# Three attention stages: scratch ordered by place in the head, six loads a stage, value products of four heads side by side, maxima six heads ahead

## The chip, the cores and the metric

The program runs on all 8 cores of one Trainium2 chip. Each core computes half of the tokens of one of four batches at the very end, but runs the layers before that for its whole batch of 512 tokens by itself; there is no traffic between cores. The time is device microseconds of the slowest core, median over runs: 1480.03 us for the kernel before (three runs, 1476.24 to 1481.38).

## The reference

A chain of four layers of small models, each with an attention (or recurrent) part and a mixture of experts, on a residual stream of 4 x 512 tokens of 128 channels. Only the two layers with softmax attention are touched:

```python
# layer 0: 16 heads of 16, causal
q, k, v, gate, y = split(layer_norm(x) @ W_in.T + b_in)
q = q * exp(-2 * log_scale) / sqrt(16)            # per head
k = (1 - sm) * k + sm * shift(k, 1)               # sm = sigmoid(smear_factor), per head
s = q @ k.T + cumsum(sigmoid(y))[key]             # plus causal mask
o = softmax(s) @ v ; out = (o * silu(gate)) @ W_out.T
# layer 1: 16 heads of 8, not causal
c = softmax(q @ k.T / sqrt(8)) @ v @ Wo + bo
# a second attention with queries from c over two sets of 256 past tokens,
# a softmax of its own for each set, the two results averaged with a gate
```

Queries and keys are float32. Their product is made in bf16 to nearly float32's precision: each number is split into three bf16 parts (high, middle, low), and six products of parts are summed in one matmul of 6 x head-size rows.

## The kernel before, in words

The program is a sequence of scopes with a barrier between them. Those touched are `l0_project` (l0p), `attention` named l0a, `l1_project` (l1p), `attention` named l1a, `l1_between` (l1m) and `attention` named l1r. All order is written out by hand: each engine's list of instructions is fixed, and semaphores tie the lists together.

**Projection and scratch.** l0p, l1p and l1m make queries and keys with the channels on the partitions, split them into three bf16 parts (line 318 to 376, class `Split`, lines 1125 to 1164), and write them to scratch in HBM, one DMA a part, with 1 KB (512 tokens) a channel. Channels stand head by head: channel = head x head-size + place in the head.

**Loads.** `attention` needs the place in the head on the partitions and the head along the free axis: QS and KS are [6 x head-size + 3 or 6, 16 heads, 512]. Six DMAs on SP's queue fill QS (line 496) and six on ScalarE's fill KS (line 658), one for each of the six pairs of parts. Each writes head-size partitions (16 in l0a, 8 in L1), and each of its runs is the 1 KB of one channel. l0a's three rows of positions follow on SP's queue (line 501); rows of ones are filled first in l0a and after the queries in L1 (lines 482, 483). TensorE waits for all of the loads (lines 585, 586).

**Prologue.** `rows(h)` makes the scores of a head with queries on the partitions, four matmuls of up to 512 keys into two PSUM banks in turn; VectorE's `maxima` reduces each to a maximum per query. The first eight heads (two units of four) run so, with nothing else beside.

**Maxima.** For each unit of four heads POOL multiplies the maxima by -0.5, TensorE transposes them (`turn`), ScalarE doubles and splits them into parts with VectorE (`negate`, `middle`, `rest`, `low`), and SP puts the parts into rows of QS by DMA (line 515).

**Loop.** For each head, TensorE makes the scores again with keys on the partitions and the negated maximum as further rows (`weigh`, two groups of two banks), ScalarE takes the exponential into PT (`exps`), and TensorE multiplies PT by the values of the head, which POOL has staged in VS padded to 32 columns (`values`, fp32, so each product is two matmul records). The result of head j of a group goes to the strip of 32 PSUM partitions j of bank 6. The products of one head follow each other; in l1r the two past sets use two strips. Between them TensorE makes the `rows` of the head eight ahead. In L1 `keep_clock` puts matmuls of no use (keepers): eight at the head of each unit, three a head with rows, two without; l0a has none. After a group of heads (four, in l1r two) ScalarE copies bank 6 (`take`), TensorE turns it (`turn_out`), and VectorE divides by the sum (`norm`).

What counts for the order: `values(h - 1)` stands behind `weigh(h)` on TensorE; PT and VS hold two heads.

## Time and profile before

| | |
|---|---|
| median of three timed runs | 1480.03 us (1476.24 to 1481.38) |
| profiled execution | 1483.85 us |
| its span, core 7 (slowest) | 1482.0 us |
| spans of the eight cores | 1463.3 to 1482.0 us |
| busy: PE / ACT / DVE / POOL | 80% / 37% / 36% / 13% of the span |
| stages on core 7: l0a | loads from 67, compute 97.5 to 183 |
| l1a | loads from 260, compute 287.7 to 418 |
| l1r | loads from 434, compute 463 to 579 |
| recurrence, from about 600 to the end | not touched |

Times are microseconds from the first instruction of the core, durations of single instructions are in ns where a row says so. PE is TensorE's matmuls, PEld its weight loads, DVE VectorE, ACT ScalarE, POOL GpSimd, SPq and ACTq the queues of SyncE and ScalarE. PEclk is the granted TensorE clock: 1.00 is 2.4 GHz and 0.50 is 1.2 GHz. A matmul's record is longer than the distance to the next one, since they are pipelined. In a row of a timeline, "x8" means eight instructions merged, with the time from the first start to the last end. The names before `<-` are what is written, those behind it what is read.

### The profile page before, as it was taken

To read this page: it belongs to the slowest core of one execution; us is meant where nothing else is said; L and a number is where in the kernel's file an instruction comes from. 1 tells how busy PE (TensorE), PEld (TensorE's weight loads), DVE (VectorE), ACT (ScalarE), POOL (GpSimd) and SP (SyncE) were. 2 spreads that over 40 slices of the span, in tenths; PEclk is the share of its full clock that TensorE was granted. 3 is DMA by queue.
4 is the path that set the end of the run, shared out by engine and by line. 5 is a ranking of instruction groups with operands and counts; after the bars stand their busy time and mean duration, and the time that the engine had idled before them with its cause. 6 is when DMAs were issued, how large, how long until landed. Compare 5 with 4: busy or idle time off the path is not lost. (4 is left out here: it accounts for less than half of the span.)

```text
span 1482.0 us, 18171 instructions; the slowest of 8 cores (1463.3 to 1482.0 us)
## 1 busy us (share of the span) xinstructions
PE 1185.4 (80%) x6128; PEld 622.2 (42%) x6128; DVE 530.4 (36%) x1758; ACT 547.8 (37%) x2266; POOL 197.9 (13%) x596
## 2 busy tenths in 40 slices
PE   3329943189934997649999999999999999998863
PEld 3104421022210222315555566666666666665543
DVE  0425164253004431641111243444444344444434
ACT  0303312023410243303444555555555455553421
POOL 0000041000000000310000011122222122222331
PEclk8657965579965598759999999999999999999996
DMA  9350002300012000000000000000000000000001
GB/s 233 90 68 2 1 8 65 46 1 1 1 29 37 2 2 4 5 15 1 1 1 1 1 1 1 1 1 1 1 1 1 1 1 1 1 1 1 1 1 49
DMA packets 31908, 25.19 MB, mean 17 GB/s; under 512 B 5782, under 2 KB 30377, under 8 KB 31547
## 3 DMA queue, kind: packets, MB, share of 16 engines
q1 hardware_dynamic: 28542, 20.79, 6.3%
q10 hardware_dynamic: 3264, 3.15, 1.7%
q8 instruction: 51, 0.84, 0.2%
q14 instruction: 51, 0.42, 0.1%
HBM read 19.92 MB, written 3.72 MB: 16 GB/s over the span
## 5 line engine op out<-in xcount | busy, mean ns | idle before, releaser
L1801 PE MATMUL ps<-rnn_busy,ident_bf 128*128 128x512 bf16 x1470 | 408.2, 380 | 0.0
L2005 ACT ACTIVATE rnn_act<-ps 64x1 f32<-64x1 f32 x1024 | 167.5, 164 | 299.8 <-PE ps L1911 283.5
L2231 DVE SCALAR_TENSOR_TENSOR rnn_history<-rnn_act,tail_sign 128x1 f32<-128x1 f32 x512 | 112.5, 220 | 433.6 <-ACT rnn_act L2007 433.5
L1912 PE MATMUL ps<-rnn_history,rnn_wh 128*128 128x1 f32 x1024 | 195.8, 261 | 0.0
L1911 PEld LDWEIGHTS ps<-rnn_history,rnn_wh 128*64 128x64 f32 x1024 | 97.8, 134 | 202.4 <-DVE rnn_history L2231 175.1
L1801 PEld LDWEIGHTS ps<-rnn_busy,ident_bf 128*128 128x128 bf16 x1470 | 154.1, 120 | 66.1 <-issue 4.6
L1912 PEld LDWEIGHTS ps<-rnn_history,rnn_wh 128*128 128x128 f32 x1024 | 152.2, 188 | 7.6
L1911 PE MATMUL ps<-rnn_history,rnn_wh 128*64 128x1 f32 x1024 | 141.4, 207 | 0.9 <-DVE rnn_history L2231 0.9
L2007 ACT ACTIVATE rnn_act<-ps 128x1 f32<-128x1 f32 x512 | 87.7, 171 | 12.3
L715 DVE TENSOR_REDUCE l1a_mx<-ps 128x1 f32<-128x512 f32 x64 | 41.7, 687 | 64.8 <-PE ps L533 63.6
L533 PE MATMUL ps<-l1r_KS,l1r_QS 48*128 48x512 bf16 x64 | 32.5, 538 | 38.1 <-DMA l1r_QS<-scratch_rqk 35.1
L533 PE MATMUL ps<-l0a_KS,l0a_QS 99*128 99x128 bf16 (+1 forms) x64 | 23.8, 398 | 48.7 <-DMA l0a_KS<-scratch_pos 44.7
L713 DVE TENSOR_REDUCE l1r_mx<-ps 128x2 f32<-128x512 f32 x64 | 41.8, 688 | 58.1 <-PE ps L533 56.9
L533 PE MATMUL ps<-l1a_KS,l1a_QS 48*128 48x512 bf16 x64 | 29.9, 493 | 39.9 <-DMA l1a_QS<-scratch_qk 36.8
L571 PE MATMUL ps<-l1a_PT,l1a_VS 128*32 128x512 f32 x128 | 56.1, 595 | 0.0
L2108 DVE SCALAR_TENSOR_TENSOR rnn_cv<-rnn_taps,tail_cols,rnn_cv 128x128 f32<-128x128 f32 x192 | 55.5, 343 | 1.2 <-ACT rnn_cv L1933 1.1
L631 ACT ACTIVATE l1a_PT<-ps 128x1024 f32<-128x1024 f32 x32 | 31.9, 1023 | 49.5 <-PE ps L553 49.0
L715 DVE TENSOR_REDUCE l0a_mx<-ps 128x1 f32<-128x128 f32 (+1 forms) x64 | 29.8, 488 | 56.8 <-PE ps L535 56.6
L631 ACT ACTIVATE l1r_PT<-ps 128x1024 f32<-128x1024 f32 x32 | 31.9, 1023 | 36.6 <-PE ps L553 36.3
L1872 PE MATMUL ps<-tri,rnn_da 128*128 128x128 f32 x256 | 43.5, 290 | 0.0
L1926 ACT ACTIVATE rnn_L<-ps,rnn_neg_sum 128x128 f32<-128x128 f32 x128 | 38.6, 367 | 5.8 <-PE ps L1872 5.8
L1882 PE MATMUL ps<-rnn_dtx,rnn_M 128*128 128x32 f32 x256 | 38.0, 273 | 1.2 <-DVE rnn_M L2099 1.2
(495 smaller groups left out, 1514.9 us busy)
## 6 DMA issues: line engine op xcount, KB each, us to landing
ex_w_in<-in_L_ffn_w_in SPq DMA_DIRECT2D x4, 512.0 KB, 6.4
ex_w_out<-in_moe_w_outT SPq DMA_DIRECT2D x4, 512.0 KB, 8.2
tail_w_in<-in_L_attn_W_in SPq DMA_DIRECT2D x1, 1552.0 KB, 10.5
scratch_qk<-l0p_parts SPq DMA_DIRECT2D x3, 512.0 KB, 2.9
l0a_KS<-scratch_qk ACTq DMA_DIRECT2D x6, 256.0 KB
l0a_QS<-scratch_qk SPq DMA_DIRECT2D x6, 256.0 KB
w_routed<-in_moe_wT SPq DMA_DIRECT2D x1, 1024.0 KB, 8.2
moe_w_gu<-in_moe_gate_upT SPq DMA_DIRECT2D x1, 1024.0 KB
```

The lines of the kernel that those rows point to most:

```text
L533: m = pe.matmul(out, QS[0:RA, h, q * P:(q + 1) * P], KS[0:RA, h, k0:k0 + kn], start=True, stop=not masked)
L571: mm = pe.matmul(core.ps[r:r + 32, 6, q0:q0 + qn], VS[:, par, kt, :], PT[:, par, off:off + qn], start=lead, stop=tail, skip_group_check=True)
L631: a.activation(PT[:, par, at:at + cols].rearrange("p (s n) -> p s n", s=2), core.ps[:, 2 + slot:4 + slot, :], ACT.Exp).then_inc(weighed, 1)
L715: v.tensor_reduce(mx[:, 0, h % UNIT, q:q + 1], src, AX.X, ALU.max).then_inc(row_max, 1)
L1801: pe.matmul(idle_ps, core.ident_bf[:], busy[:], start=True, stop=True)
L1872: m = pe.matmul(decay_ps[:, bank, place * P:(place + 1) * P], da[:, h:h + 1].broadcast_to([P, P]), core.tri[:], start=False, stop=True, sk ...
L1911: pe.matmul(gates[:, k:k + 1], wh[:, 1, 0:RNN_H], history[:, k:k + 1], start=False, stop=True, skip_group_check=True).then_inc(gate_summed, 1)
L1912: pe.matmul(ff[:, k:k + 1], wh[:, 0, :], history[:, k:k + 1], start=False, stop=True, skip_group_check=True).then_inc(summed, 1)
L2005: a.activation(act[hf * RNN_H:(hf + 1) * RNN_H, k % 2, 1:2], gates[:, k:k + 1], ACT.Tanh).then_inc(bent_s, 1)
L2007: a.activation(act[:, k % 2, 0:1], ff[:, k:k + 1], ACT.Tanh).then_inc(bent_s, 1)
L2108: m = v.scalar_tensor_tensor(out=cv[:, j, :], in0=taps[:, l, j, k:k + P], scalar=w.cols[:, l, 1 + j * M_CONV + k:2 + j * M_CONV + k], in1= ...
L2231: v.scalar_tensor_tensor(out=history[:, k + 1:k + 2], in0=act[:, k % 2, 1:2], scalar=w.sign[:], in1=act[:, k % 2, 0:1], op0=ALU.add, op1=A ...
```

## The change

**Scratch.** The weights of queries and keys are permuted on the host so that channels stand place by place (channel = place x 16 + head). The scratch tensors become [side (query, key), part, channel, token], with the parts in the order middle, high, low, so that two neighbouring parts are contiguous. The six pairs of parts are then three runs of two. Each load takes two parts: 32 partitions in l0a, 16 in L1, and 16 KB contiguous for a partition, in HBM and in SBUF; three DMAs for QS and three for KS. l0p stores with two DMAs a part instead of one. l1p's second job (keys of the past tokens) no longer makes and stores an unused query half.

**Attention.** `rows` and `maxima` run six heads ahead (LEAD) instead of eight. The keepers go, but for one before each score matmul of heads 4 and 5 in the prologue, now in l0a too. POOL negates and splits the maxima with queries on the partitions; TensorE turns all parts in one bf16 matmul, and ScalarE copies them once. `values` runs over a whole group of heads when all of its exponentials are there: one block of products with each head for one key tile, over four strips, spread as a block a head over the next group's heads. PT and VS hold two groups of heads.

```diff
-QUERY_PART = (0, 0, 1, 1, 0, 2)
-KEY_PART = (0, 1, 0, 1, 2, 0)
+PLACE_OF_PART = (1, 0, 2)
+QUERY_RUNS = (0, 0, 1)
+KEY_RUNS = (0, 1, 0)
+RUN = 2
+LEAD = 6
...
-                for part, place in enumerate(QUERY_PART):
-                    sp.dma_start(QS[part * DH:(part + 1) * DH, :, :], scr["qk"][0, place, 0:HEADS * DH].rearrange("(h e) t -> e h t", e=DH)).then_inc(loaded_q, 16)
+                for n, place in enumerate(QUERY_RUNS):
+                    sp.dma_start(QS[n * RUN * DH:(n + 1) * RUN * DH, :, :], scr["qk"][0, 0, place:place + RUN].rearrange("a (e h) t -> (a e) h t", e=DH)).then_inc(loaded_q, 16)
...
+                def turn(u, outs):
+                    pe.wait_ge(mx_split, u + 1)
+                    if outs > 0:
+                        pe.wait_ge(normed, outs)
+                    pe.matmul(core.ps[0:PARTS * MXR, 7, 0:P], msplit[:].rearrange("p j n -> p (j n)"), core.ident_bf[:], start=True, stop=True).then_inc(turned, 1)
...
+                def values(m, part):
+                    if part == 0:
+                        if m > 0:
+                            pe.wait_ge(taken, m)
+                        pe.wait_ge(staged, U * (m + 1))
+                        pe.wait_ge(weighed, 2 * U * (m + 1))
+                    for j in range(U):
+                        for k in range(SETS):
+                            kt = ROUNDS * k + part
+                            off, q0, qn = places[kt]
+                            r = 32 * (j * SETS + k)
+                            held = (m * U + j) % HELD
+                            mm = pe.matmul(core.ps[r:r + 32, 6, q0:q0 + qn], VS[:, held, kt, :], PT[:, held, off:off + qn], start=(part == 0), stop=(part == ROUNDS - 1), skip_group_check=True)
+                    if part == ROUNDS - 1:
+                        mm.then_inc(valued, 1)
...
+                for h in range(LEAD):
+                    rows(h, keepers=1 if h >= UNIT else 0)
+                    if h == UNIT:
+                        turn(0, 0)
...
+                turns, outs = 1, 0
+                for h in range(HEADS):
+                    ahead = h + LEAD
+                    if h % UNIT == 0:
+                        pe.wait_ge(maxima_in, 16 * PARTS * SETS * (h // UNIT + 1))
+                    if ahead < HEADS:
+                        rows(ahead, (0, 1))
+                    weigh(h, 0)
+                    if ahead < HEADS:
+                        rows(ahead, (2, 3))
+                    if ahead % UNIT == 0 and ahead <= HEADS:
+                        turn(turns, outs)
+                        turns += 1
+                    weigh(h, 1)
+                    if h >= U:
+                        values(h // U - 1, h % U)
+                    if h % U == 0 and h >= 2 * U:
+                        turn_out(outs, turns)
+                        outs += 1
+                for part in range(ROUNDS):
+                    values(GROUPS - 1, part)
+                for m in range(outs, GROUPS):
+                    turn_out(m, turns)
...
+                def keep_maxima(u):
+                    a.wait_ge(turned, u + 1)
+                    if u > 0:
+                        a.wait_ge(maxima_in, 16 * PARTS * SETS * u)
+                    a.activation(mparts[:], core.ps[0:PARTS * MXR, 7, 0:P], ACT.Copy).then_inc(mx_kept, 1)
...
+                def split_maxima(u):
+                    g.wait_ge(row_max, (u + 1) * (UNIT * NR))
+                    if u > 0:
+                        g.wait_ge(turned, u)
+                        g.wait_ge(mx_split, u)
+                    flat = mx[:, u % 2].rearrange("p k h q -> p (k h q)")
+                    g.tensor_scalar(mxs[:], flat, -1.0, None, ALU.mult).then_inc(mx_taken, 1)
+                    g.wait_ge(mx_taken, u + 1)
+                    own(g.tensor_copy(msplit[:, 0], mxs[:]))
+                    own(g.tensor_tensor(mrest[:], mxs[:], msplit[:, 0], ALU.subtract))
+                    own(g.tensor_copy(msplit[:, 1], mrest[:]))
+                    g.tensor_tensor(msplit[:, 2], mrest[:], msplit[:, 1], ALU.subtract).then_inc(mx_split, 1)
...
-                for c in range(2):
-
-                    a.activation(sp_.src[:, b % 2, c], core.ps[:, 5, :], ACT.Identity, bias=cols[:, 2:3]).then_inc(filled, 1)
+                a.activation(sp_.src[:, b % 2, 1], core.ps[:, 5, :], ACT.Identity, bias=cols[:, 2:3]).then_inc(filled, 1)
```

In l1a and l0a a group is four heads (U = 4) with four key tiles (ROUNDS = 4); in l1r it is two heads of two sets (U = 2, SETS = 2) with two key tiles of each set (ROUNDS = 2).

## Rows read from the trace of the kernel before

**Rows 1.** Cores view: two slowest cores, span and mean granted clock.

```profile
core 5: 1473.9 us, clock 0.872
core 7: 1482.0 us, clock 0.867
```

**Rows 2.** Stages of core 7: stretch, length, busy by engine, PEclk, DMA share, GB/s.

```profile
67.00:97.50 30.50, 0.00 (x0) 0.01 (x1) 0.00 (x0) 1.49 (x2) 0.71 (x2) 0.50 0.87 111
260.00:287.70 27.70, 0.00 (x0) 0.02 (x1) 0.00 (x0) 0.20 (x1) 0.74 (x2) 0.50 0.50 60
434.00:463.00 29.00, 0.12 (x1) 0.13 (x2) 0.41 (x1) 0.20 (x1) 0.75 (x2) 0.50 0.50 60
97.50:121.00 23.50, 17.71 (x77) 6.41 (x78) 16.14 (x36) 1.46 (x5) 0.79 (x4) 0.50 0.01 1
121.00:183.00 62.00, 60.67 (x330) 28.14 (x327) 17.08 (x43) 24.94 (x43) 3.86 (x16) 0.94 0.01 2
287.70:316.30 28.60, 23.23 (x44) 4.55 (x45) 20.84 (x34) 1.46 (x5) 0.74 (x4) 0.50 0.01 2
316.30:417.50 101.20, 100.38 (x306) 26.13 (x305) 23.87 (x44) 36.12 (x43) 3.48 (x16) 1.00 0.00 1
463.00:491.00 28.00, 22.59 (x42) 4.39 (x41) 20.87 (x34) 1.46 (x5) 0.79 (x4) 0.50 0.04 6
491.00:514.00 23.00, 23.00 (x50) 4.09 (x48) 8.40 (x14) 6.45 (x7) 0.22 (x1) 0.50 0.01 1
514.00:578.00 64.00, 63.31 (x272) 18.24 (x271) 19.23 (x45) 32.06 (x40) 3.31 (x15) 1.00 0.01 1
1455.60:1462.40 6.80, 0.00 (x1) 0.01 (x1) 0.47 (x2) 1.28 (x1) 0.00 (x0) 0.50 0.73 245
```

**Rows 3.** Line 533 view: idle before the score matmuls, by what ended it.

```profile
  DMA l1a_QS<-scratch_qk: 36.8, 1
```

**Rows 4.** DMA issues: queue, count, size of each.

```profile
l0a_QS<-scratch_qk SPq DMA_DIRECT2D x6, 256.0 KB
l1a_QS<-scratch_qk SPq DMA_DIRECT2D x6, 128.0 KB
```

**Rows 5.** Timeline of l1p: start, length, engine, line, tile, shape, count.

```profile
250.89 1.25 ACT L1232 ACTIVATE l1p_split_src<-ps,l1p_cols 128x512 f32<-128x512 f32 x2
255.68 1.22 DVE L1153 TENSOR_TENSOR l1p_split_parts<-l1p_split_src,l1p_split_parts 128x1024 bf16<-128x1024 f32 x1 [1.19 <-ACT l1p_split_parts L1145]
```

**Rows 6.** Timeline, l1a's loop.

```profile
322.27 3.62 PE L571 MATMUL ps<-l1a_PT,l1a_VS 128*32 128x512 f32 x8
335.38 3.62 PE L571 MATMUL ps<-l1a_PT,l1a_VS 128*32 128x512 f32 x8
339.05 2.11 PE L522 MATMUL ps<-l1a_busy,ident_bf 128*128 128x512 bf16 x9
```

**Rows 7.** Timeline, l1r's loop.

```profile
534.81 1.92 PE L571 MATMUL ps<-l1r_PT,l1r_VS 128*32 128x512 f32 x8
```

**Rows 8.** Timeline, l1a's last two heads, matmuls and weight loads.

```profile
410.86 5.37 PE L571 MATMUL ps<-l1a_PT,l1a_VS 128*32 128x512 f32 x16
412.60 0.14 PEld L571 LDWEIGHTS ps<-l1a_PT,l1a_VS 128*32 128x32 f32 x3 [0.32 <-issue]
```

**Rows 9.** Groups by line, 463 to 582: count, busy, mean ns, idle before.

```profile
L713 DVE TENSOR_REDUCE l1r_mx<-ps 128x2 f32<-128x512 f32 x64 | 41.8, 688 | 58.1 <-PE ps L533 56.9
L631 ACT ACTIVATE l1r_PT<-ps 128x1024 f32<-128x1024 f32 x32 | 31.9, 1023 | 36.6 <-PE ps L553 36.3
L691 POOL TENSOR_TENSOR l1r_mxs<-l1r_mx,half_neg 128x32 f32<-128x32 f32 x4 | 1.0, 239 | 59.2 <-DVE l1r_mx L713 59.2
```

**Rows 10.** Tile l1r_QS: DMA issue ns min/median/max, and time to landing.

```profile
L515 SPq DMA_DIRECT2D l1r_QS<-l1r_mparts x24: 503/574/1155, 481.7 to 551.8; - x24
DMA to landing us min/median/max: 1.7/1.7/2.7
```

**Rows 11.** Timeline, l0a's loop.

```profile
139.14 2.34 PE L571 MATMUL ps<-l0a_PT,l0a_VS 128*32 128x512 f32 x8
```

More of the change, by code:

```diff
@@ L427 @@
 UNITS = HEADS // UNIT
+LEAD = 6
 def attention(core, name, plan, scr, V, O):
-    KEEP, BURST = (0, 0) if name == "l0a" else (1, 8)
     DH = plan.dh
@@ L556, in weigh, with turn_out @@
                     m.then_inc(scored, 1)
[L558 to L574 removed]
+                places = {}
+                for g, group in enumerate(plan.cols):
+                    for slot, col, kt, q0, qn, _ in group:
+                        places[kt] = (plan.exps[g][2] + (slot - plan.exps[g][0]) * BANK + col, q0, qn)
+                def values(m, part):
[13 more added lines that the diff above has]
+                        mm.then_inc(valued, 1)
+                def turn_out(m, turns):
                     pe.wait_ge(taken, m + 1)
[L577 removed]
+                    pe.wait_ge(mx_kept, turns)
                     if m > 0:
@@ L588, in _ @@
                     pe.wait_ge(filled, 32)
-                for h in range(2 * UNIT):
+                for h in range(LEAD):
+                    rows(h, keepers=1 if h >= UNIT else 0)
                     if h == UNIT:
                         turn(0, 0)
-                    rows(h)
-                pe.wait_ge(negated, 1)
                 pe.wait_ge(filled, 32)
@@ L596, in _ @@
                     pe.wait_ge(sets_written, 16 * SETS * PARTS)
-                for u in range(UNITS):
-                    more = u + 1 < UNITS
-                    if more:
-                        turn(u + 1, max(G * u - 1, 0))
-                    pe.wait_ge(row_max, NR * min(UNIT * (u + 2), HEADS))
-                    keep_clock(core.ps[:, row_banks[0], :], BURST)
-                    pe.wait_ge(maxima_in, 16 * PARTS * SETS * (u + 1))
-                    for j in range(UNIT):
-                        h = UNIT * u + j
-                        m = h // U
-                        ahead = h + 2 * UNIT
-                        for k, which in enumerate(((0, 1), (2, 3))):
-                            if ahead < HEADS:
-                                rows(ahead, which[:1] if k else which, KEEP)
-                            weigh(h, k)
-                        if ahead < HEADS:
-                            rows(ahead, (3,))
-                        if h % U == 1 and h > 1:
-                            turn_out(m - 1, u + 2 if more else u + 1)
-                        if h > 0:
-                            values((h - 1) % U, (h - 1) % 2, h - 1, (h - 1) // U)
@@ L635, in take @@
                 def take(m):
-                    a.wait_ge(valued, U * m + U)
+                    a.wait_ge(valued, m + 1)
                     if m > 0:
```

223 lines of the change are left out of this document (91 added, 132 removed).

## The prediction

> **What bounds the kernel now.** I read the cores first: the slowest core is 7 with 1482.0 us, core 5 follows with 1473.9 [rows 1]. The profiled execution took 1483.85 us, so 1.85 lie around the span; the median of the three timed runs is 1480.03, 3.8 less. Then the table by stage [rows 2]. The change touches three attention stages of layers 0 and 1, each a load stretch and a compute stretch. In the load stretches (67 to 97.5, 260 to 287.7, 434 to 463) TensorE does nothing while the DMA queues move 111, 60 and 60 GB/s; the waits name the loads as what the first score matmul stands for [rows 3]. That is some 87 us with every engine idle. In the compute stretches TensorE is 100.38 of 101.20 us busy in l1a's loop, 60.67 of 62.00 in l0a's; VectorE is at 24 and 17. So loops are bound by TensorE, prologues (97.5 to 121, 287.7 to 316.3, 463 to 491) by the alternation of score matmul and maximum, at a granted clock of 0.50 (1.2 GHz).
>
> **Change 1, the loads.** Before, one DMA writes 16 partitions (256 KB) in l0a and 8 partitions (128 KB) in L1, in 1 KB runs; six of each per side [rows 4]. The rate goes with the partitions: 111 GB/s at 16, 60 at 8 [rows 2]. The bytes are 3.1 MB in l0a (27 us at that rate, the rest of 30.5 is issue and the three position rows behind them) and 1.57 MB in each L1 stage (25 us). After, a DMA writes 32 and 16 partitions in runs of 16 KB. L1 then has the shape l0a has now: 1.57 MB at 111 is 14, or at twice 60 it is 13: 12.5 us less in each. For 32 partitions no row exists; bounds are no gain, and the 245 GB/s of 128-partition weight loads (last line of [rows 2]) with 13 us. I take a doubling again, 13.5 us, as the two known steps lie on a line: 13 less. The position rows still follow the queries on SP's queue. Sum: 38 us less (0 to 44). Behind the loads nothing else is late: the fill of ones and l1r's set rows are issued behind them, but only the loop needs them, 18 us later.
> The Trainium skill (SBUF — State Buffer, Door 1: the DMA port swizzle) says that DMA bandwidth goes by how many of 16 SBUF ports the partitions reach, four partitions to a port: 8 partitions reach two, 16 four, 32 eight. By its figure of about 27 GB/s a port l0a's load would run at some 218 GB/s, 14.5 us, an estimate, 1 us over mine.
>
> **Change 2, the writes to scratch.** l0p issues six DMAs for three; the last pair follows the low part and is over before the position row, so nothing. l1p's second job drops one of two 0.63 us fills on ScalarE and halves four passes (two of ScalarE, two of VectorE, 1.23 us for the last) that stand in a chain: 0.6 + 4 x 0.5 = 2.5 us less [rows 5].
>
> **Change 3, value products side by side.** A head's products are 8 matmuls (two per fp32 product). In l1a all go to one strip of 32 columns and start every 0.43 us: 3.62 us [rows 6]. In l1r two strips are used, and the same 8 take 1.92 [rows 7]: strips really run together. After, every block of 8 goes over four strips, two on each. Bounds: 0.9 (all four together) and 1.85 (no more than two). Where l1a's heads 14 and 15 meet (16 matmuls in 5.37 us, not 7.2), the second strip's weights go in, three loads in one stretch at 412.60, when (412.60 - 410.86)/0.43 = 4 of the first strip's eight have started [rows 8]: TensorE looks some four matmuls ahead (or the strip waited for head 15's exponentials, and it looks further). With that reach strips 0 to 2 start at once and strip 3 one step later, 3 steps of 0.43 instead of 8: I take 1.3 us.
> The Trainium skill (TensorEngine Tiling (Array Packing), Theoretical Speedup) gives up to 4x for 32 columns. With 4x the block would be 0.9 us and the whole 20 us lower than my sum, as an estimate; the trace shows 1.9x for two strips.
>
> **Change 4, the loop.** At 2.4 GHz a bf16 matmul of 512 columns costs 0.215 us (nine keepers: (2.11 - 0.39)/8 [rows 6]), a maximum 0.69, an exponential of 1024 columns 1.02 [rows 9]. l1a, a head with scores ahead: from the end of the second maximum TensorE does the fourth score (0.26), the second weigh pair (0.43), the values (1.3), the next first score, which reaches VectorE 0.44 later, and two maxima follow (1.38): 3.8, with turn_out 4.0. VectorE needs 2.75 of it. Today's period is 6.55 ((335.38 - 322.27)/2 [rows 6]).
> l1a: prologue of six heads: four at 2.9 (8 heads and the turn are 28.6 - 3.9 of keepers now), two with keepers where TensorE at 1.2 GHz is the longer, 8 x 0.43 = 3.4 each; the turn comes after head 4, at 14; copy, three issues of 0.57 and 1.7 to landing [rows 10] end at 18. POOL's five operations in place of one (0.24 each [rows 9], bounds 1.2 to 2) hide behind head 4, and without that cover would cost 1.5. Loop: four heads without values, bound by VectorE, 2.76 each; six at 4.0; six without scores, where TensorE (0.86 + 1.3 + turn) passes ScalarE's 2.07: 2.4 each; last group 7.7. Sum 18 + 35 + 14.4 + 7.7, with 1 for the second unit's maxima, which arrive only just in time: 76 to 77 against 129.8: 53 less. The keepers that go are in this.
> l1r: prologue 19.5 (six maxima DMAs at 0.57); two heads at 2.76; eight at 3.8 plus half a turn_out of 0.6 and of VectorE's longer norm, 4.35; six at 2.6; end 5.5: 81, with stalls 83 against 115: 32 less.
> l0a: prologue 17.5; four heads at 2.1, six at 2.6 (TensorE: scores 0.75, weigh 0.75, values 2.34 now [rows 11], 0.8 after, turn 0.15), six at 1.9, end 5.5, and 2 of waits for maxima, whose head lead fell from eight to six: 60 against 85: 25 less.
> SP's queue carries only the maxima in the loops, so nothing stands behind its new waits. If ScalarE reaches keep_maxima early it waits for the turn with the next exponential behind it; in these periods it has 1.5 us of slack, in l0a less.
>
> **The clock.** The loop loses its keepers, and scores use only 48 rows of the array. In l1r on core 7 the clock stayed at 0.50 from 491 to 514 although TensorE was busy for all 23.00 us, 50 matmuls; it was 1.00 afterwards [rows 2]. So dense work alone does not raise it at once. The eight keepers at one go before l1a's loop were followed by 1.00; now eight stand among eight scores. Once up, it stayed up in l1a's loop with values on a quarter of the array. I expect it to rise when the first four-strip values come: some heads at twice the TensorE cost, 6 in l1a, 4.5 in l1r, 1.5 in l0a: 12 us (0 to 75, below).
>
> **Sum.** 38 + 2.5 + 53 + 32 + 25 - 12 = 138.5 less than 1483.85 is 1345.4; less 3.8 for the median: **1342 us**.
>
> **Rivals.**
> (a) The L1 loops stay at 1.2 GHz. For: 491 to 514. Against: every stretch with values reached 1.00 in the end. l1a: four heads +0.7, six at 6.2, six at 4.6, end +6: 35 more; l1r likewise 40 more. 1342 + 75 - 12: 1405.
> (b) Strips no more than two at a time. For: the trace has only two. Against: nothing in it limits to two. Blocks of 1.85: l1a +8, l0a +5, l1r +7: 1362. The other way, all four together, 1322.
> (c) The loads do not gain, because each engine's 16 KB runs into one partition are slow or HBM is. Against: 111 against 60. 1380.
> (d) Slower than before: the scratch is now contiguous over the whole DMA, and if that puts a DMA on one engine instead of all, an engine gives 245/(16 x 0.73) = 21 GB/s [rows 2]: 150 us in l0a and 75 in each L1 stage, 223 more than now: 1342 + 38 + 223 = 1603. It decides when 6.3 MB take over 100 us more than today's 77, below 36 GB/s. Against: the weight loads, contiguous too, reach 245 GB/s.
>
> **How the numbers follow.** Forecast 0.62; (a) 0.16; (b) 0.13; (c) 0.06; (d) 0.03. The range takes in the early clock and four strips together (1342 - 12 - 20, and 2 of the loads) and reaches (a): 1308 to 1408. Faster by over 0.3% (what a measurement of this kernel can tell from no change) in all but (d) and a little for a mishap not seen: 0.96, within 0.01, slower 0.03.
>
> **What would show it.** Load stretches of 17, 15 and 16 us, at 200 and 110 GB/s; blocks of 8 value matmuls in 1.3 us (0.9: four together; 1.9: two); a head in l1a every 4.0 us, with VectorE near 0.7 busy; granted clock at 1.00 within two blocks of values. It is wrong if the three compute stretches together are not about 220 us, or if the gain lies elsewhere than in loads (27%) and loops.

## The result, and the profile after

The changed kernel takes 1382.6 us (median of four runs, 1375.9 to 1385.6) where the kernel before takes 1480.7 on the same chip: a ratio of 0.9333 with a 95% interval of 0.9289 to 0.9378, 98 us less. Here and below a time is the median of all executions of a kernel, and a ratio leaves out the profiled execution and those in which cores ran markedly slower. The forecast was 1342, so a good two thirds of the expected gain came. The profiled execution took 1384.99 us. Three of its cores, cores view (compare [rows 1]):

```profile
core 2: 1383.0 us, clock 0.842
core 3: 1382.6 us, clock 0.835
core 5: 1366.8 us, clock 0.850
```

And of its page the busy times, and the granted clock over the span in 40 slices:

```profile
PE 1094.6 (79%) x5916; PEld 596.8 (43%) x6008; DVE 523.6 (38%) x1734; ACT 538.6 (39%) x2241; POOL 208.1 (15%) x644
PEclk9659865556558775788999999999999999999986
```

Core 2 is the one that is read below. TensorE is busy for 1094.6 us of 1383.0, 79% of the span (80% before). The row PEclk already points at what is missing: a long run of fives and sixes in the slices where the attention stages of layer 1 lie (from the seventh on). The mean clock of every core is 0.835 to 0.851, where the two cores of [rows 1] had 0.867 and 0.872. The kernel does less, and TensorE does it at a lower clock. The table by stage says where (start to end, length, busy time of each engine, PEclk, DMA share, GB/s; the loads first, as in [rows 2]):

```profile
70.00:95.70 25.70, 0.00 (x0) 0.02 (x1) 0.00 (x0) 1.49 (x2) 1.42 (x2) 0.50 0.64 132
231.00:248.50 17.50, 0.00 (x0) 0.03 (x1) 0.00 (x0) 0.20 (x1) 1.42 (x2) 0.50 0.79 96
360.00:376.40 16.40, 0.03 (x1) 0.06 (x2) 0.41 (x1) 0.20 (x1) 0.00 (x0) 0.50 0.87 103
95.70:112.00 16.30, 12.79 (x59) 4.97 (x61) 11.40 (x24) 0.27 (x1) 1.47 (x7) 0.64 0.01 2
112.00:158.00 46.00, 38.14 (x355) 19.41 (x352) 19.74 (x46) 23.49 (x39) 5.92 (x29) 0.96 0.01 2
248.50:269.00 20.50, 18.26 (x33) 3.39 (x34) 15.58 (x24) 0.27 (x1) 1.39 (x7) 0.50 0.01 1
269.00:343.00 74.00, 70.81 (x250) 16.83 (x250) 28.16 (x49) 35.18 (x39) 5.53 (x29) 0.59 0.01 1
376.40:396.00 19.60, 17.38 (x32) 3.21 (x33) 15.19 (x23) 0.27 (x1) 1.51 (x7) 0.50 0.08 10
396.00:464.00 68.00, 60.79 (x268) 16.32 (x267) 31.73 (x65) 37.17 (x43) 6.00 (x29) 0.79 0.01 2
```

l1a's loop is the striking row. Before, it ran 101.20 us at a clock of 1.00 [rows 2]; now it runs 74.00 at 0.59, and TensorE is busy for 70.81 of them. It hardly waits, it is slow. l0a's loop, with blocks of the same four strips and no keepers either, is the opposite: TensorE is busy for 38.14 of 46.00 us only, and the clock is 0.96. The clock records of the eight cores say the same more sharply: in l1a the clock rises only 81 to 96 us after the stage's first score, in stages of 93 to 99.5 us; in l1r it rises after 45 to 81 of 87 to 97 us; in l0a after 12 to 15 of 61 to 62.

The value products themselves do what the change says, better than forecast. Timeline of TensorE, l1a, core 2, at a granted clock of 0.50 (start, length, what, count; compare [rows 6]):

```profile
284.58 1.06 PE L537 MATMUL ps<-l1a_KS,l1a_QS 48*128 48x512 bf16 x2
285.44 1.06 PE L555 MATMUL ps<-l1a_QS,l1a_KS 51*128 51x512 bf16 x2
286.42 1.93 PE L578 MATMUL ps<-l1a_PT,l1a_VS 128*32 128x512 f32 x8
291.81 1.93 PE L578 MATMUL ps<-l1a_PT,l1a_VS 128*32 128x512 f32 x8
...
314.74 1.93 PE L578 MATMUL ps<-l1a_PT,l1a_VS 128*32 128x512 f32 x8
```

A block of eight takes 1.93 us at half the clock; before, it took 3.62 at the full one. Two blocks lie 291.81 - 286.42 = 5.39 us apart, and between them scores and `weigh` follow each other with no idle time. The sixth block starts at 314.74; over these five heads, one with a turn_out, a head takes (314.74 - 286.42)/5 = 5.7 us.

A ledger on core 2 against the terms of the forecast (which has its stage lengths on core 7 of before, and the 12 us for the clock in a sum of their own):

| part | forecast | core 2 after | over |
|---|---|---|---|
| first score of l0a | 97.5 - 13 = 84.5 | 95.7 | 11.2 |
| l0a, compute | 60 | 62.0 | 2.0 |
| l0a's end to l1a's first score | 105.2 - 15 = 90.2 | 90.8 | 0.6 |
| l1a, compute | 76.8 | 93.3 | 16.5 |
| l1a's end to l1r's first score | 45.5 - 12.5 = 33.0 | 34.6 | 1.6 |
| l1r, compute | 83.4 | 86.7 | 3.3 |
| behind l1r (not touched) | 903.6 | 919.9 | 16.3 |
| set aside for the clock | 12 | | -12 |
| sum | 1343.5 | 1383.0 | 39.5 |

The first row is two things: the load itself is 25.4 us where 17.5 were forecast, and it starts at 70.3 us instead of 66.9. In the mean of eight cores the start moved by 1.3 us only (68.2 to 69.5).

The forecast named its own sign of being wrong: three compute stretches that are together not about 220 us. They are 62.0 + 93.3 + 86.7 = 242.0 on core 2, and 249 in the mean of the eight cores, where the 12 us set aside for the clock would allow 232.

The part behind l1r is 901 to 904 us on the six cores other than 2 and 3; on these two TensorE was granted 0.81 for some 115 us of the recurrence in this execution, which no line of the change reaches. The six others end at 1363.8 to 1373.3, though l1a takes 99.2 to 99.5 us on four of them. Without that stretch the profiled execution would be some 10 us nearer to the forecast; a gap of 30 stays, and the experiments are about it.

One part of the gap lies in the base of the forecast. It took l1r's length before, 115 us, from core 7, where the clock was 0.50 from 491 to 514 [rows 2]. On the seven other cores the clock rose 27 to 30 us after l1r's first score (51 on core 7), and l1r took 105 to 106 us. Core 0 before, in the same stretch:

```profile
491.00:514.00 23.00, 22.49 (x93) 6.36 (x94) 12.21 (x23) 10.84 (x14) 1.12 (x5) 1.00 0.01 2
```

So some ten of the 32 us forecast for l1r were core 7's late rise, and not the loop's.

### The profile page after: what moved, and what is told of

It reads as the page before. It is cut to its first block and busy times, and to the rows that moved or that the text cites. A ratio compares the mean times of both kernels' runs of the same rounds, so it can differ in the third digit from the quotient of the medians.

```text
span 1383.0 us, 17745 instructions; the slowest of 8 cores (1363.8 to 1383.0 us)
## 1 busy us (share of the span) xinstructions
PE 1094.6 (79%) x5916; PEld 596.8 (43%) x6008; DVE 523.6 (38%) x1734; ACT 538.6 (39%) x2241; POOL 208.1 (15%) x644
## 5 line engine op out<-in xcount | busy, mean ns | idle before, releaser
L1789 PE MATMUL ps<-rnn_busy,ident_bf 128*128 128x512 bf16 x1381 | 398.9, 389 | 4.2 <-issue 0.3
L1900 PE MATMUL ps<-rnn_history,rnn_wh 128*128 128x1 f32 x1024 | 199.4, 264 | 0.0
L1789 PEld LDWEIGHTS ps<-rnn_busy,ident_bf 128*128 128x128 bf16 x1470 | 156.9, 122 | 68.7 <-issue 17.3
L1900 PEld LDWEIGHTS ps<-rnn_history,rnn_wh 128*128 128x128 f32 x1024 | 155.8, 192 | 7.6
L537 PE MATMUL ps<-l1a_KS,l1a_QS 48*128 48x512 bf16 x64 | 35.3, 619 | 26.8 <-DMA l1a_KS<-scratch_qk 24.3
L537 PE MATMUL ps<-l0a_KS,l0a_QS 99*128 99x128 bf16 (+1 forms) x64 | 19.8, 346 | 45.7 <-DMA l0a_KS<-scratch_pos 39.4
L537 PE MATMUL ps<-l1r_KS,l1r_QS 48*128 48x512 bf16 x64 | 32.0, 548 | 28.8 <-DMA l1r_QS<-scratch_rqk 23.7
L719 DVE TENSOR_REDUCE l0a_mx<-ps 128x1 f32<-128x128 f32 (+1 forms) x64 | 29.2, 488 | 41.3 <-PE ps L539 40.9
L2006 POOL TENSOR_SCALAR rnn_rstd<-rnn_ms 128x1 f32<-128x1 f32 x36 | 7.9, 219 | 227.6 <-ACT rnn_sq L1981 198.5
## 6 DMA issues: line engine op xcount, KB each, us to landing
tail_w_in<-in_L_attn_W_in SPq DMA_DIRECT2D x1, 1552.0 KB, 11.2
l0a_QS<-scratch_qk SPq DMA_DIRECT2D x3, 512.0 KB, 16.5
```

What stands on the lines that cost most here:

```text
L537: m = pe.matmul(out, QS[0:RA, h, q * P:(q + 1) * P], KS[0:RA, h, k0:k0 + kn], start=True, stop=not masked)
L719: v.tensor_reduce(mx[:, held, 0, h % UNIT, q:q + 1], src, AX.X, ALU.max).then_inc(row_max, 1)
L1789: pe.matmul(idle_ps, core.ident_bf[:], busy[:], start=True, stop=True)
L1900: pe.matmul(ff[:, k:k + 1], wh[:, 0, :], history[:, k:k + 1], start=False, stop=True, skip_group_check=True).then_inc(summed, 1)
```

## The experiments

Each kernel below is the changed one with the edit shown, unless said otherwise. "Stage length" is from a stage's first score matmul to its last matmul, per core, from the trace.

### e1 and e2: the two halves of the change alone

e1 has the new scratch order and the loads, with the attention loops of the kernel before:

```diff
-    sp.dma_start(QS[part * DH:(part + 1) * DH, :, :], scr["qk"][0, place, 0:HEADS * DH].rearrange("(h e) t -> e h t", e=DH)).then_inc(loaded_q, 16)   # six of them
+    sp.dma_start(QS[n * RUN * DH:(n + 1) * RUN * DH, :, :], scr["qk"][0, 0, place:place + RUN].rearrange("a (e h) t -> (a e) h t", e=DH)).then_inc(loaded_q, 16)   # three of them
...
```

> The scratch and loads of the change (and l1p's shorter second job), with the attention of before. If the load stretches of the changed kernel are all of this part's worth, it gives 11 us in each L1 load, 5 in l0a's and 2.5 in l1p: 30 us less than before, ratio 0.980. If the earlier start also changes when the clock rises in the loops, it is off that by 5 or more to either side. Forecast on record had 40 for this part (ratio 0.973).

Measured: 1453.5 us against 1483.4, ratio 0.9812 [0.9777, 0.9847]. The stage lengths are as before on most cores (l0a 83 to 85.5, l1a 129 to 130, l1r 105 to 106). Cores 4 and 5, which end last in the profiled execution, took 95 us for l0a, at a granted clock of 0.81 for 68 us of it, and core 0 took 136 for l1a, where the clock rose 44 us after the first score instead of 28 to 30. The stretches between stages fell from 104 and 43 us to 90 and 33.5, and l0a's load from 30.4 to 24.5, all in the mean of eight cores.

e2 is the reverse, the new attention loops on the old scratch and loads:

```diff
-QUERY_RUNS = (0, 0, 1)
-KEY_RUNS = (0, 1, 0)
-RUN = 2
+QUERY_PART = (0, 0, 1, 1, 0, 2)
+KEY_PART = (0, 1, 0, 1, 2, 0)
...
```

> The attention of the change with the scratch and the twelve loads of before. If the parts add up, it takes 98 - 30 = 68 us from before, ratio 0.954, with L1 loops at a granted clock of 0.50 for most of their length as in the changed kernel. If the loads' new shape were what keeps the clock low, the L1 loops would run at 1.00 here and the ratio be near 0.93.

Measured: 1409.7, ratio 0.9542 [0.9474, 0.961]. The stretches between stages are nearly as before (102, 42.6), and the three stages together as after (l0a 61 to 62, l1a 86.4 on six cores and 99.5 on two, l1r 91 to 101). The gains are 29.9 and 73.6 us and add up to 103.5, against 98 for the whole, which is as near as the interval of e2 (some 10 us to either side) can tell: two independent halves. So the loads with l1p's shorter job were forecast at 38 + 2.5 and gave about 30, and the loops at 110 - 12 = 98 and gave about 70.

### e6: what in the loads brings the gain

```diff
-    for n, place in enumerate(QUERY_RUNS):
-        sp.dma_start(QS[n * RUN * DH:(n + 1) * RUN * DH, :, :], scr["qk"][0, 0, place:place + RUN].rearrange("a (e h) t -> (a e) h t", e=DH)).then_inc(loaded_q, 16)
+    for n in range(PAIRS):
+        place = QUERY_RUNS[n // RUN] + n % RUN
+        sp.dma_start(QS[n * DH:(n + 1) * DH, :, :], scr["qk"][0, 0, place].rearrange("(e h) t -> e h t", e=DH)).then_inc(loaded_q, 16)
... (the same for KS)
```

> The changed kernel with six DMAs a side in each attention stage instead of three, so 16 partitions (l0a) or 8 (layer 1) each as before, but each still reads and writes runs of 16 KB. Theory partitions: one DMA's rate goes with the partitions it writes, so the load stretches of layer 1 go back to 25 to 27 us at 60 GB/s from 17 at 100, l0a's to 30, and the kernel is 20 to 25 us slower than the change: 1403 to 1410. Theory run length: the runs of 16 KB instead of 1 KB bring the gain, so the stretches stay at 17 and 25 us and the time within 4 us of 1383.

Measured: 1421.5 (one run), 39 us over the change and beyond the 20 to 25 that were expected. The loads account for most of it: they are 9.8 + 13.0 + 12.8 = 36 us longer than the change's in the mean of eight cores. The three load stretches of core 4, l0a, l1a and l1r:

```profile
71.00:105.30 34.30, 0.00 (x0) 0.00 (x0) 0.00 (x0) 1.49 (x2) 1.40 (x2) 0.50 0.76 99
241.30:270.70 29.40, 0.00 (x0) 0.00 (x0) 0.00 (x0) 0.20 (x1) 1.42 (x2) 0.50 0.47 56
387.70:416.60 28.90, 0.00 (x0) 0.00 (x0) 0.42 (x1) 0.20 (x1) 0.99 (x2) 0.50 0.48 59
```

The rate goes with the partitions that a DMA writes, as the forecast had it: 56 and 59 GB/s at 8 partitions, 96 and 103 at 16 (after) and 99 at 16 (l0a here), with runs of 16 KB in all. One thing goes along with the partitions in every run here: the size of a DMA, 128 KB at 8 partitions, 256 at 16 and 512 at 32; no run takes the two apart. From the first DMA issue to the first score, mean of eight cores: 30.4, 26.9 and 26.1 us before, 23.6, 16.6 and 16.4 after, 33.4, 29.6 and 29.2 in e6. The long runs alone are no gain; at the same number of partitions they are 3 us worse. The Trainium skill (SBUF — State Buffer, Door 1: the DMA port swizzle) counts the ports that the partitions reach, two for 8 and four for 16; the step from 56 to 96 GB/s agrees with it, at 28 and 24 GB/s a port. The DMA share tells more. From 8 partitions to 16 it rises (0.47 to 0.79): in mid-load some 8 packets are under way at a time in e6's l1a, and 16 in the change's. From 16 to 32 partitions that number stays at 16, and what halves is the time of a packet of 16 KB: 2.4 us on ScalarE's queue in l1a's load and 1.2 in l0a's (after, core 2). So the number of DMA engines at work does not explain the second step.

### e8: l0a's load

l0a's load was forecast at 17.5 us and takes 25.4. TensorE's wait names the position rows, and SP issues them 13 us after the fill (83.5 against 70.7), behind the wait for it. The waits of the changed kernel, core 2 (what, waited in total, times, longest):

```profile
PE ps L537 <- DMA l0a_KS<-scratch_pos: 39.4, 1, 39.4
```

Its tile l0a_KS on SP's queue (durations, first and last start):

```profile
L504 SPq DMA_DIRECT2D l0a_KS<-scratch_pos x3: 221/246/253, 83.5 to 84.1; - x3
L486 SPq DMA_DIRECT2D l0a_KS<-in_ones x1: 272/272/272, 70.7 to 70.7; - x1
```

And its load stretch in four pieces:

```profile
70.00:75.00 5.00, 0.00 (x0) 0.00 (x0) 0.00 (x0) 1.49 (x2) 1.42 (x2) 0.50 0.59 108
75.00:85.00 10.00, 0.00 (x0) 0.00 (x0) 0.00 (x0) 0.00 (x0) 0.00 (x0) 0.50 1.00 198
85.00:90.00 5.00, 0.00 (x0) 0.00 (x0) 0.00 (x0) 0.00 (x0) 0.00 (x0) 0.50 0.51 125
90.00:95.70 5.70, 0.00 (x0) 0.02 (x1) 0.00 (x0) 0.00 (x0) 0.00 (x0) 0.50 0.16 46
```

In its middle ten us the load runs at the expected 200 GB/s. What is long is the tail at 46. e8 (which has the keepers of e5 as well, see there) takes the late rows out of it:

```diff
-    sp.dma_start(KS[base:RB, :, :], ones.broadcast_to([RB - base, HEADS, SEQ])).then_inc(filled, 16)
+    sp.dma_start(KS[RA:RB, :, :], ones.broadcast_to([RB - RA, HEADS, SEQ])).then_inc(filled, 16)
...
+    sp.dma_start(KS[base:base + POS, :, :], scr["pos"][:, 0]).then_inc(loaded_k, 16)      # behind the fills, ahead of the queries
...
     sp.wait_ge(filled, 32)
-    for j in range(POS):
-        sp.dma_start(KS[base + j:base + j + 1, :, :], scr["pos"][j:j + 1, 0]).then_inc(loaded_k, 16)
```

> As e5, and in l0a's load the fill with ones covers only the six rows of place A, and the three position rows go in one DMA of three partitions right behind it on SP's queue, with no wait for the fill. Theory order: the last 5 us of the load stretch (90 to 95.7, at 48 GB/s) stand for the small fill that lands late among the large packets and holds SP's position rows back. Then l0a's load takes 19 to 20.5 us instead of 25.7, and the kernel is 5 to 6 us under e5 (0.4%). Rival: the load is bound by the large packets of the slowest engine, and the rows only happen to be last: then 24 to 25.7 us, and no difference to e5.

The rows are now issued at 68.8, and the wait names the queries instead. The load, first issue to first score, is 23.7 us in the mean of eight cores, against 23.6. Waits of e8, core 2:

```profile
PE ps L536 <- DMA l0a_QS<-scratch_qk: 36.1, 1, 36.1
```

Its tile l0a_KS on SP's queue, and behind it the end of the load in two pieces:

```profile
L498 SPq DMA_DIRECT2D l0a_KS<-scratch_pos x1: 290/290/290, 68.8 to 68.8; - x1
```

```profile
73.00:83.00 10.00, 0.00 (x0) 0.00 (x0) 0.00 (x0) 0.00 (x0) 0.00 (x0) 0.50 1.05 223
83.00:90.10 7.10, 0.00 (x0) 0.02 (x1) 0.00 (x0) 0.00 (x0) 0.00 (x0) 0.50 0.16 42
```

The theory of the order falls. The tail is there without the late rows: for 7 us the DMA share is 0.16, so a few engines still work and most have run dry. Which of them have more to do, and why, no run tells. By the rule of the ports in the Trainium skill (SBUF — State Buffer, Door 1: the DMA port swizzle) the forecast had an estimate of 14.5 us at 218 GB/s for this load; that agrees with the middle (198 and 223 GB/s) and not with the whole. The four executions take 1383.0 to 1404.3 us (median 1397.5; ratio 0.9365 [0.9271, 0.9459]), beside e5's 1390.4 to 1400.7 on the same chip: the spread is e5's clock, and no gain of the load shows in it.

### e4: the blocks of four strips

```diff
-    for j in range(U):
-        for k in range(SETS):
-            kt = ROUNDS * k + part
+    j = part
+    for k in range(SETS):
+        for i in range(ROUNDS):
+            kt = ROUNDS * k + i
```

> The changed kernel, but each block of value products is one head's (in l0a and l1a one strip, in l1r two), not one key tile's of four strips. Theory 1 (four strips run at once: 8 matmuls in 1.9 us at 1.2 GHz): blocks of 6.9 us at 1.2 GHz or 3.5 at 2.4 in l1a; 50 us slower than the change if the clock rises in the loop, 100 if it does not. Theory 2 (the gain of the change comes from the order and the shorter prologue, not from strips): within 15 us of the changed kernel.

Measured: 1419.2, ratio 0.9585 [0.9546, 0.9624], some 37 us slower than the change, so theory 1 holds, at less than its 50 us. l0a takes 80.4 us instead of 62, l1a 113 to 117 instead of 93 to 99.5, l1r 92 to 98. It also showed something that was not looked for. Its clock in l1a rises about 41 us after the first score, in the first of its one-strip blocks, and stays up on seven of eight cores (core 1 is without it for 3.5 us). Timeline, core 4:

```profile
305.48 4.97 PE L579 MATMUL ps<-l1a_PT,l1a_VS 128*32 128x512 f32 x8
312.89 3.62 PE L579 MATMUL ps<-l1a_PT,l1a_VS 128*32 128x512 f32 x8
```

So the one-strip loop gets 2.4 GHz after 41 us and the four-strip loop only after 81 to 96, with the same keepers. The two kernels differ in nothing but the order and the strips of the value products, so it is these that make the difference. In l1r it is the same (34 to 51 us against 45 to 81).

### e3: a burst ahead of the loop

```diff
-    rows(h, keepers=1 if h >= UNIT else 0)
+    rows(h, keepers=1 if h >= UNIT and name == "l0a" else 0)
...
+pe.wait_ge(row_max, NR * LEAD)
+keep_clock(core.ps[:, row_banks[0], :], 0 if name == "l0a" else 12)
```

> The changed kernel, but in L1 the eight single keepers of heads 4 and 5 go and twelve keepers stand at one go between the last prologue maximum and the loop. Theory 1 (the missing gain is the clock: L1 loops ran at 1.2 GHz): the clock is 1.00 from the loop on, l1a's compute falls from 94 to 72 us, l1r's from 87 to 78, and the whole is 25 to 30 us faster than the changed kernel, ratio to before 0.914. Theory 2 (the loop is longer because of waits between TensorE and VectorE, whatever the clock): no gain, 3 us slower than the change from the keepers.

Measured: 1383.1, ratio 0.9345 [0.9306, 0.9385], no different from the change. Core 4, four pieces of l1a:

```profile
244.70:266.70 22.00, 19.18 (x37) 4.09 (x37) 15.48 (x24) 0.27 (x1) 1.40 (x7) 0.50 0.02 3
266.70:270.70 4.00, 3.50 (x14) 0.91 (x12) 3.08 (x6) 1.90 (x2) 0.00 (x0) 0.93 0.00 0
270.70:308.20 37.50, 37.50 (x109) 8.78 (x107) 19.95 (x32) 17.68 (x20) 3.48 (x18) 0.50 0.01 2
308.20:332.00 23.80, 21.05 (x134) 5.46 (x133) 4.04 (x10) 15.32 (x18) 2.08 (x11) 1.00 0.01 1
```

The burst raises the clock on all eight cores, 20 to 22.5 us into the stage, and 3 to 7 us later it is down again. So the run decides between neither of its two theories. On four cores the clock then rose for good 61 to 63 us into l1a instead of 81 to 96, and l1a took 85 to 87 us; on the others it rose at 95 to 97 and l1a took 98.5 to 100; l1r took 3 us more than in the change, in the mean of eight cores. The time of the kernel did not change. The third row is worth a long look: TensorE is busy for 37.50 of 37.50 us at half its clock, and the clock does not rise. The Trainium skill (TensorE: Matmul & The Clock Gate, HAM oscillation — how this bites in real kernels) puts a fall of the clock down to stretches in which TensorE stands idle. Here the clock fell after a stretch in which TensorE was busy for 3.50 of 4.00 us and idle for no more than 0.2 at a time, and stayed down with no idle time at all; the measurement decides. Which property of the matmuls makes the difference is not tested. The keepers use 128 rows of the array, the score matmuls of layer 1 48 to 51. In l0a, where the clock holds without keepers in the loop, they use 99 to 102, and matmuls of the causal mask with 128 rows stand beside them. The one-strip blocks of e4 have the same rows as the four-strip ones and take the array for longer (3.62 against 1.00 us at full clock). So neither the rows alone nor the busy time alone sorts all of these.

### e5, e9 to e12: keepers within the loop

e5 puts ten keepers ahead of each layer-1 loop and three in each head that has scores ahead (but none in head 0), into banks that are free then; two in each of the last six. As in e3, the single keepers of heads 4 and 5 go in layer 1:

```diff
+kept = name in ("l1a", "l1r")
+if kept:
+    pe.wait_ge(row_max, NR * LEAD)
+    keep_clock(core.ps[:, row_banks[0], :], 10)
...
     weigh(h, 0)
+    spare = core.ps[:, 2 + plan.cols[1][0][0], :]
+    if kept and h > 0:
+        pe.wait_ge(weighed, 2 * h)
+        keep_clock(spare, 2 if ahead < HEADS else 2)
     if ahead < HEADS:
-        rows(ahead, (2, 3))
+        rows(ahead, (2,))
+        keep_clock(spare, 1 if kept and h > 0 else 0)
+        rows(ahead, (3,))
```

> The changed kernel, with ten keepers at one go ahead of the loop of each layer-1 stage and two or three keepers in every head of these loops (two in the last six heads), where the changed kernel has none. Theory clock: what the layer-1 loops lack against the forecast is TensorE at its lower level. Then the granted clock is 1.00 from about 20 us into each stage to its end, l1a's compute stretch takes 72 to 76 us instead of 93 to 99, l1r's 78 to 84 instead of 87 to 97, and the kernel comes out 25 to 30 us under the change: ratio 0.913 to 0.918 to the kernel before, against 0.933 of the change. Rival: the loops are held by waits between TensorE, VectorE and ScalarE, and a faster TensorE only waits more. Then the clock is up but the stretches stay within 3 us, or grow by the keepers, some 50 times 0.22 us = 11 us a stage at most: ratio 0.933 to 0.945. Third: the clock falls again in spite of the keepers; then the stretches grow by 5 us or more and the records show 0.50.

Measured: 1395.3 (1390.4 to 1400.7), slower than the change, against an expected gain of 25 to 30 us. But the cores of one execution fall apart into two kinds. l1a from 20 us after its first score to its end, core 0 and core 1, and l1r's of core 1:

```profile
265.30:326.30 61.00, 58.03 (x295) 14.92 (x292) 27.95 (x48) 35.62 (x39) 5.54 (x29) 1.00 0.01 1
...
262.40:350.20 87.80, 85.28 (x295) 17.88 (x292) 28.56 (x48) 35.88 (x39) 5.54 (x29) 0.65 0.00 1
...
402.70:466.50 63.80, 60.53 (x311) 16.45 (x308) 31.57 (x63) 38.07 (x43) 6.00 (x29) 1.00 0.01 2
```

The same 295 matmuls take 61.00 us at a clock of 1.00 and 87.80 at 0.65. This is the cleanest pair of the study: nothing but the clock differs. l1a is 80 us long on cores 0, 5 and 7, and 107 to 113 on the five others; the slower kind pays for its keepers too. On those five the clock had risen at +20.6 to +21.2 us and fallen at +24.0 to +24.6. In that stretch head 0 runs, which had no keepers.

When the clock rose sorts the two kinds. In e5 and e8 together there are 29 stages of layer 1 in which it rose with the burst: it held to the end in all eight in which it had risen by +20.5 us, and was down again by +27 in all 21 in which it rose at +20.6 or after. All cores run the same list of instructions, so a rise some tenths of a us later meets another part of it. That this is why the clock falls is argued; e9, which changes that part, fits it.

e9 gives keepers to head 0, and makes the burst fourteen:

```diff
-keep_clock(core.ps[:, row_banks[0], :], 10)
+keep_clock(core.ps[:, row_banks[0], :], 14)
...
+first, second = (3, 2) if h < UNIT else (2, 1) if ahead < HEADS else (2, 0)      # keepers per head, in the two places of e5
```

> As e5, with fourteen keepers ahead of the loop instead of ten and five in each of its first four heads (head 0 had none in e5). In e5 the clock stayed up to the end of l1a's loop on three cores (stretch 80 us) and fell about 24 us into the stage on five (107 to 113 us); the fall follows the stretch in which head 0 ran without keepers. Theory first head: with keepers there the clock stays up on every core, l1a takes 79 to 82 us and l1r 82 to 85 on all eight, and the slowest core ends at 1355 to 1362: ratio 0.917 to 0.921. Rival: the fall comes from TensorE's share in the whole of the loop, and the three cores were lucky; then stretches of both lengths appear again, and the ratio is 0.93 to 0.945 as in e5.

Measured: 1366.6, ratio 0.9202 [0.9154, 0.9251]. l1a is 83.0 to 83.2 us on all eight cores: the theory of the first head holds for l1a, at 1 us more than expected. In l1r five cores lose the clock again for a while, from +71 to +75 (l1r is 86.6 to 96.3 on the eight), so a part of the rival is true too.

e10 takes some away later: `(3, 2) if h < UNIT else (1, 1) if ahead < HEADS else (1, 0)`.

> As e9 in the first four heads, but two keepers instead of three in heads 4 to 9 and one instead of two in the last six: 12 matmuls fewer in each layer-1 stage, 2.6 us at 0.215 each. If the clock holds with so few, l1a takes 77 to 80 us, l1r 80 to 83, and the kernel is 3 to 5 us under e9. If it falls on some cores, these show 100 us and more, and the kernel is 10 to 30 us over e9.

Measured: 1351.5, ratio 0.9121 [0.9093, 0.9149]. l1a is 80.4 to 81.7 on seven cores and 95.6 on the eighth (down from +40 to +71), l1r 84.9 to 85.4 on all. It is 12 us under e9 by the ratios and 15 by the medians, not 3 to 5. Some of that is behind l1r, where cores 0 to 3 of e9's profile took 907 to 918 us, at a granted clock of 0.81 for a part of it, against 902 here; some is l1r, which held better with fewer keepers, and that is not explained.

e11 has none behind the first four heads, `(3, 2) if h < UNIT else (0, 0)`, and so tests the forecast's sentence that the clock, once up, stays up:

> As e10 ahead of the loop and in its first four heads, and no keepers after that (e10 has two in heads 4 to 9 and one in the last six: 18 a stage). This is the forecast's own assumption by itself: once the clock is up and the four-strip value products run, it stays up without keepers. If so, the kernel is two stages times 18 times 0.215 us = 7.7 us at most under e10 (1351.5): 1344 to 1349, l1a at 77 to 79 us and l1r at 81 to 84. Rival: scores of 48 rows with four-strip values are not enough work for it; then the clock falls within the stage on all or nearly all cores, later than in e3 (25 to 28 us), and the stretches are 85 to 100 us: 1360 to 1380.

Measured: 1367.5, ratio 0.9245 [0.9226, 0.9265]. Core 6 and core 0, l1a from 20 us after its first score to its end, and under them TensorE's timeline on core 6:

```profile
261.10:320.40 59.30, 53.41 (x278) 14.30 (x277) 27.88 (x48) 34.87 (x39) 5.57 (x29) 0.99 0.01 1
...
265.70:341.80 76.10, 72.64 (x278) 17.29 (x277) 28.05 (x48) 35.09 (x39) 5.57 (x29) 0.70 0.01 1
```

```profile
279.83 1.06 PE L578 MATMUL ps<-l1a_PT,l1a_VS 128*32 128x512 f32 x8
280.83 0.60 PE L537 MATMUL ps<-l1a_KS,l1a_QS 48*128 48x512 bf16 x2
283.35 1.06 PE L578 MATMUL ps<-l1a_PT,l1a_VS 128*32 128x512 f32 x8
...
298.35 1.07 PE L578 MATMUL ps<-l1a_PT,l1a_VS 128*32 128x512 f32 x8
```

Where it holds, this is the kernel that was forecast: seven cores end at 1338.5 to 1347.0, with compute stretches of 60 to 63, 78.2 to 78.6 and 82.6 to 85.8 us. A head without turn_out takes 3.52 us (283.35 - 279.83), and the mean of five, one of them with it, is (298.35 - 279.83)/5 = 3.70. But core 0 loses the clock in l1a from +38.7 to +83.1 and ends at 1364.9, and the time is that of the slowest core. In each of the four runs one to three cores end at 1359 or more. "Once up, it stays up" is true on most cores and false where it counts. The order of rises holds in l1a here too: seven cores rose at +20.2 to +20.95 and kept the clock, core 0 rose at +21.65 and lost it. In e10 and e12 the cores that rose by +22.7 kept it in l1a, and the three that rose at +23.0 or later lost it. In l1r no such order shows in e9 to e12.

e12 is e10 without keepers in the last six heads:

> As e10, but no keepers in the last six heads, which have no scores ahead. Six matmuls fewer a stage, 1.3 us each and 2.6 together at most: 1349 if the clock holds in them. If it falls there, its fall costs little, since some 20 us are left: 5 to 10 us a stage on the cores where it does, 1355 to 1365.

Measured: 1347.9 (1347.5 to 1358.2), ratio 0.9108 [0.9093, 0.9123], as expected (1349), and the best kernel of the study: 9% under the kernel before and about 2.5% under the change (1347.9 against 1382.6, each on its own chip, where the kernels before took 1479.7 and 1480.7). Three spans of its profiled execution, in which cores 2 and 3 lost the clock in l1a from +40 to +71:

```profile
core 3: 1356.4 us, clock 0.877
core 6: 1344.2 us, clock 0.884
core 7: 1338.5 us, clock 0.886
```

### e7: maxima eight heads ahead

```diff
-LEAD = 6
+LEAD = 8
```

> The changed kernel with the maxima eight heads ahead instead of six. The prologue of each stage takes two heads more, 2 times 2.9 to 3.4 us, the loop two heads with scores fewer, 2 times 2.1 us of score matmuls at the lower level: some 1 to 3 us more per layer-1 stage, 0 to 2 in l0a, 3 to 8 in all, 1386 to 1391. Rival: the loop gets shorter by as much because the tail without scores is longer and its heads cheaper: within 3 us of 1383.

Measured: 1387.9 (one run). l0a 63 to 64 us (62 after), l1a 98.3 to 105.3 (93 to 99.5), l1r 89 to 93.7 (87 to 97). In the mean of eight cores the three stages are 8 us longer together; the one run's time, 1387.9 against 1375.9 to 1385.6, hardly tells it from the change. The shorter lead is worth a few us at most, and not one of the things that the gain hangs on.

## Why the prediction was right or wrong

**The bound.** The loads were exposed, and the loops were TensorE's. Both halves moved the end by what their own stretches lost (e1, e2).

**The loads.** The rule was right as far as e6 can show it: the rate goes with the partitions, or with the size of the DMA that went along with them, and not with the runs. The L1 stretches were forecast at 15 and 16 us and are 16.6 and 16.4 in the mean. The term for l0a was mis-sized: 17.5 forecast, 23.6 in the mean and 25.4 on core 2. The rate of 200 GB/s was right for the middle ten us. What the sum left out is the end of the transfer, 10.7 us in which the share falls from 0.51 to 0.16.

**The writes to scratch.** Right: l1p's chain is some 2.5 us shorter. Its second job has one fill of 0.67 us where [rows 5] has two in 1.25, and VectorE's passes take 0.69 us where [rows 5] has 1.22. The stretch from l0a's end to l1a's first score is 0.6 us from the forecast.

**The blocks of eight.** Taken at 1.3 us, measured 1.00 from the block's start to the next matmul's (280.83 - 279.83), which is the bound "all four together" (0.9) within 0.1. The step that failed here is the reading of [rows 8], three weight loads after four matmuls, as a look-ahead of four. The parenthesis beside it (the strip waited for the exponentials, and TensorE looks further) fits what came. The Trainium skill (TensorEngine Tiling (Array Packing), Theoretical Speedup) has up to 4x for 32 columns; the row here gives 3.62/1.00 = 3.6.

**The loop.** At the clock that was assumed for them, the loops came out as forecast or a little better: a head of 3.70 us against 4.0 in l1a (both with turn_out), 78.5 against 76.8 us for the stage with e11's 34 keepers in it, 83 to 84 against 83.4 for l1r, 61 to 62 against 60 for l0a.

**The clock.** Here the forecast was wrong. It had the clock rise with the first blocks of values, within two of them. In l1a the first block is at 286.4 on core 2 and the clock rises at 329.3, when nine blocks have run at 0.50. The trace before had the warning in it, and the forecast named it: 23.00 us of 23.00 busy at 0.50 [rows 2]. What was not drawn from it is that the change takes from TensorE the work beside which the clock had been up: the keepers, and two thirds of the time in value matmuls. The 12 us set aside should have been 18 to 28: that is what l1a and l1r of one core take together (180 to 190.5 us) above the 78.5 and 83.5 of e11's cores that kept the clock. Another step failed with it, the premise "once up, it stayed up": it was read in a loop with keepers, and e3, e5 and e11 have it fall in loops with none or few. Rival (a), which had 75 for both loops at 1.2 GHz throughout, describes l1a on every core until its last 4 to 13 us, and half of l1r or more. It came out cheaper than its 1405 because the blocks did: a head takes 5.7 us at 1.2 GHz, not 6.2. A part of this is luck in the number: the blocks were reckoned 0.3 us too dear, which hid some 16 x 0.3 = 5 us a stage (an estimate) of what the clock was reckoned too cheap.

**The base.** The sum starts from the slowest core and takes l1r's 115 us from it; ten of these were that core's late clock (seven others: 105 to 106). It also sets nothing aside for what makes a core the slowest after the change: 16 us behind l1r on core 2, at a granted clock of 0.81.

**The rest.** Rival (b) is refuted by the 1.93 and 1.06 us blocks, (c) by e1 and e6, (d) by e1.

That the clock is what the layer-1 loops lacked is shown: the same 295 matmuls in 61.00 and 87.80 us (e5), and 1347.9 us with 46 keepers a stage against 1382.6 with eight. Open: what of the work keeps the clock up, why it rises some tenths of a us earlier on one core than on another, why l1r held in e10 and not in e9, and why two cores at a time run at 0.81 for a stretch (2 and 3 in the change, 4 and 5 in e1). Also open is the tail of l0a's load.

## What to carry to other kernels

When a change makes TensorE's work denser, by strips side by side or fewer passes, ask for each stretch what will keep the clock up afterwards, and price the stretch at both levels; a busy share of 100% in the trace is no proof of the full clock. Where the clock is in doubt on eight cores, look at it core by core: the median core says what the kernel can do, the slowest one what it does. When a forecast starts from the slowest core, compare its stages with the other cores' first, so that what is only that core's bad luck is not counted as gain. And for a DMA from scratch, count the partitions that it writes before its runs, and take the tail of the transfer from a trace, not from the rate of its middle.

## What was not expected of the hardware

- TensorE at 1.2 GHz for 37.50 us while busy for all of them, and in the same stage at 2.4 GHz after it (e3, core 4).
- Two kinds of cores in one execution of the same program: 61.00 and 87.80 us for the same 295 matmuls (e5, cores 0 and 1), sorted by whether the clock rose 20.5 or 20.6 us into the stage.
- TensorE busy for 38.14 of 46.00 us at a clock of 0.96 (l0a), and for 70.81 of 74.00 at 0.59 (l1a), in the same kernel without keepers in either loop.
- Adding matmuls makes the kernel faster: e12 issues twelve more in each layer-1 stage than e11 and is 20 us under it (1347.9 against 1367.5, same chip).
- Runs of 16 KB instead of 1 KB into the same number of partitions: 29.6 and 29.2 us instead of 26.9 and 26.1 (e6 against before).
